# Small buffers moved behind the large ones in SBUF, in an attention and mixture-of-experts kernel

## The diff under test

Nine small buffers move to the end of the list of declarations. Their sizes for each partition are: table_probe 4 bytes, stage_sb 32, neg_max, row_sum and row_inv 16 each, gate_bc 256, shared_bc and unshared 32 each, coef 288. All other buffers have sizes that are multiples of 512 bytes, and after the change each of them begins at 128 modulo 512 bytes. No instruction is changed.

```diff
         bias = sb("bias", [P, B, S])
-        table_probe = sb("table_probe", [P, 1])
-        stage_sb = sb("stage_sb", [1, B], I32)
         qT = [sb(f"qT{i}", [P, DT, S]) for i in range(2)]
         kT = [sb(f"kT{i}", [P, DT, S]) for i in range(2)]
         probs = [sb(f"probs{i}", [P, ST, S]) for i in range(2)]
         probsT = sb("probsT", [P, ST, S])
-        neg_max = sb("neg_max", [P, 2, ST])
-        row_sum = sb("row_sum", [P, 2, ST])
-        row_inv = sb("row_inv", [P, 2, ST])
         acc = sb("acc", [P, DT, B * S])
         x1hi = sb("x1hi", [P, DT, B * S], F32R)
         x1lo = sb("x1lo", [P, DT, B * S], F32R)
-        gate_bc = sb("gate_bc", [P, B * E])
-        shared_bc = sb("shared_bc", [P, B])
-        unshared = sb("unshared", [P, B])
-        coef = sb("coef", [P, (E + 1) * B])
         up_in = sb("up_in", [P, 2 * DT, F])
...
         y = [sb(f"y{i}", [P, 2, D]) for i in range(2 * NB)]
+        table_probe = sb("table_probe", [P, 1])
+        stage_sb = sb("stage_sb", [1, B], I32)
+        neg_max = sb("neg_max", [P, 2, ST])
+        row_sum = sb("row_sum", [P, 2, ST])
+        row_inv = sb("row_inv", [P, 2, ST])
+        gate_bc = sb("gate_bc", [P, B * E])
+        shared_bc = sb("shared_bc", [P, B])
+        unshared = sb("unshared", [P, B])
+        coef = sb("coef", [P, (E + 1) * B])
```

## The computation

```python
def attention(query, key, value, braak_embed, braak_stages):
    q = query + braak_embed[braak_stages][..., None]     # added along d as a column
    attn = softmax(einsum('bsd,btd->bst', q, key))
    return einsum('bst,btd->bsd', attn, value)

def experts(h, gating_probs, sg, Wg, Wu, Wd, Sg, Su, Sd):
    g = einsum('bsd,edf->ebsf', h, Wg)
    u = einsum('bsd,edf->ebsf', h, Wu)
    outs = einsum('ebsf,efd->ebsd', silu(g) * u, Wd)
    expert = einsum('be,ebsd->bsd', gating_probs, outs)
    shared = einsum('bsf,fd->bsd', silu(h @ Sg) * (h @ Su), Sd)
    return (1.0 - sg) * expert + sg * shared             # sg: one number for each b

x = x + attention(x, fside, fside, braak_embed, itok)    # B, S, D = 8, 256, 256
x = x + experts(x, fside_Bx8, condB[:, None, None], Wg, Wu, Wd, Sg, Su, Sd)   # E, F = 8, 1024
```

## The kernel as it stood

| | before |
|---|---|
| median of three runs, us | 1265.81 |
| lowest and highest run, us | 1264.86, 1266.85 |
| span of the profiled execution, us | 1262.9 |
| HBM read and written, MB | 35.69, 2.10 |
| TensorE's share of the chain that ended last | 98% |
| mean granted clock of TensorE | 1.000 |

### One profiled run, no edit

How to read it: one execution, slowest core, us unless ns; L and a number is a source line. 1 busy time by engine, 2 the same in 40 slices (tenths; PEclk the granted TensorE clock), 3 DMA queues, 4 the chain that set the end, 5 groups by cost and what they waited for, 6 DMA issues and landing times.

```text
span 1262.9 us, 14613 instructions
## 1 busy us (share of the span) xinstructions
PE 1252.3 (99%) x5440; PEld 1015.0 (80%) x5440; DVE 673.2 (53%) x1217; ACT 271.6 (22%) x507; POOL 5.8 (0%) x17
## 2 busy tenths in 40 slices
PE   8999999999999999999999999999999999999998
PEld 6888888888888888888888888888888888888886
DVE  4754465446544564456444644465445644564443
ACT  4611131112211221123111311131112211231111
POOL 1000000000000000000000000000000000000000
PEclk9999999999999999999999999999999999999999
DMA  7320002000200020001100020002000200000001
GB/s 227 107 100 1 1 1 100 0 0 0 100 0 0 0 100 0 0 0 60 40 0 0 0 100 0 0 0 100 0 0 0 100 0 0 0 0 1 17 17 34
DMA packets 25298, 38.00 MB, mean 30 GB/s; under 512 B 1266, under 2 KB 20978, under 8 KB 25282
## 3 DMA queue, kind: packets, MB, share of 16 engines
q1 hardware_dynamic: 24928, 36.97, 8.5%
q0 software_dynamic: 352, 0.82, 0.2%
q10 hardware_dynamic: 2, 0.00, 0.0%
HBM read 35.69 MB, written 2.10 MB: 30 GB/s over the span
## 4 chain that ended last, share of the span: by engine, by line
PE 98%; DVE 1%; ACT 0%; DMA 0%; SPq 0%; issue 0%; DVEq 0%
PE bank L276 64%; PE bank L286 31%; PE bank L246 1%; PE bank L266 1%; DMA bias<-in_L_cond_braak_embed 0%; PE bank L321 0%; PE bank L254 0%; PE bank L230 0%; PE bank L236 0%; SPq L161 0%; DVE acc L480 0%; DVE h L492 0%; ACT L386 0%; DVE acc L507 0%; ACT x1hi L382 0%
## 5 line engine op out<-in xcount | busy, mean ns | idle before, releaser
L276 PE MATMUL bank<-x1hi,up_lo 128*128 128x512 f32 x1152 | 457.9, 397 | 0.0
L276 PE MATMUL bank<-x1hi,up_hi 128*128 128x512 f32 x1152 | 456.4, 396 | 0.0
L276 PE MATMUL bank<-x1lo,up_hi 128*128 128x512 f32 x1152 | 455.0, 395 | 0.8 <-DVE h L492 0.8
L492 DVE TENSOR_TENSOR h<-bank,silu 128x512 f32<-128x512 f32 x288 | 199.1, 691 | 363.4 <-PE bank L276 359.8
L386 ACT ACTIVATE silu<-bank 128x512 f32<-128x512 f32 x288 | 173.1, 601 | 810.8 <-PE bank L276 810.7
L276 PEld LDWEIGHTS bank<-x1lo,up_hi 128*128 128x128 f32 x1152 | 216.4, 188 | 52.5 <-issue 0.9
L276 PEld LDWEIGHTS bank<-x1hi,up_hi 128*128 128x128 f32 x1152 | 217.4, 189 | 50.9
L276 PEld LDWEIGHTS bank<-x1hi,up_lo 128*128 128x128 f32 x1152 | 216.4, 188 | 50.5
L286 PE MATMUL bank<-h_hi,down_hi 128*128 128x512 f32 x576 | 225.8, 392 | 0.0
L286 PE MATMUL bank<-h_hi,down_lo 128*128 128x512 f32 x576 | 225.2, 391 | 0.0
L286 PE MATMUL bank<-h_lo,down_hi 128*128 128x512 f32 x576 | 225.2, 391 | 0.0
(11 more groups left out here) (41 smaller groups left out, 151.7 us busy)
## 6 DMA issues: line engine op xcount, KB each, us to landing
up_in<-in_L_cond_Wg SPq DMA_DIRECT2D x7, 1024.0 KB, 4.8
up_in<-in_L_cond_Wu SPq DMA_DIRECT2D x7, 1024.0 KB, 7.0
down_in<-in_L_cond_Wd SPq DMA_DIRECT2D x7, 1024.0 KB, 9.4
xn<-in_x SPq DMA_DIRECT2D x8, 256.0 KB, 4.6
kn<-in_fside_BxSxS SPq DMA_DIRECT2D x8, 256.0 KB, 4.8
vn<-in_fside_BxSxS SPq DMA_DIRECT2D x8, 256.0 KB, 4.3
out<-y SPq DMA_DIRECT2D x8, 256.0 KB, 2.2
up_in<-in_L_cond_Wg SPq DMA_DIRECT2D x4, 256.0 KB, 3.2
```

Source lines behind the costliest of these rows:

```text
L276: last = pe.matmul(ps[j % 2][:, :], w[:, at + d, f * P:(f + 1) * P], a[:, d, n * BLK:(n + 1) * BLK], start=(d == 0 and k == 0), stop=(d == ...
L492: dve.tensor_tensor(h[j % 2][:, :], u_ps[j % 2][:, :], silu[j % 2][:, :], ALU.mult).then_inc(h_done, 1)
```

## Forecast, written ahead of the run

TensorE was taken to bound the kernel, with no work added or removed. Most weight went to no effect, against 11 us faster (1254 us) or 6 us slower (1272 us); the forecast was 1265.0 us, range 1254 to 1269 us.

## Measured

Run time went down by 2.3%.

The kernel after takes 1236.11 us (median of four runs, 1235.73 to 1236.91) against 1265.34 us before (also four runs now, 1264.52 to 1266.85), a ratio of 0.9774 with a 95% interval of 0.9763 to 0.9786: 29.2 us faster.

The account below looks back on a forecast made before the run.

Parts of the forecast that it names:

- TensorE's pace sets the time: Whole kernel: TensorE busy 1252.3 us of the 1262.9 us span, expert part streaming without a gap, one matmul every 231 ns.
- the comparison: Expert part before the change: twelve up matmuls at 233 ns each against six down ones at 230 ns, a 3 ns difference.
- the size of the effect: Up matmuls: if the whole difference came from where x1hi and x1lo start, 3456 x 3.3 ns = 11 us, giving 1254 us.
- the weighing: Whole kernel: chances 0.33 for faster by over 0.2%, 0.52 for within 0.2%, 0.15 for slower by over 0.2%.
- no effect: Expert-part matmuls: the start address of operands does not change their pace; most weight, 0.52 for within 0.2%.
- The rival for slower: Down matmuls fall to the up ones' pace as engine streams meet more often: 1728 x 3.3 ns = 6 us, 1272 us; 0.15.

## Looking back

### Why the prediction was wrong

**The main cause.** The gain comes from the distance in SBUF between the moving operands x1hi and x1lo and the weights that TensorE loads for its matmuls. Before, x1hi and x1lo began at 288 modulo 512 bytes and the weights at 384, because the gate buffers stood between them; after, both begin at 128. With x1hi and x1lo alone put at 128 in the kernel before, 256 modulo 512 bytes from the weights, the kernel took 1236.13 us, all of the gain; with those two alone moved back to 288 in the kernel after, it took 1264.64 us, none of it. That it is the distance and not the start is shown by two more runs: with the weights alone moved by 160 bytes the kernel took 1270.61 us, and with every large buffer moved by those 160 bytes 1236.55 us.

**What the prediction had right.** It said that TensorE's pace sets the time, and that the change can act only through the places of operands. The granted clock was 1.00 in the stretches of both traces, no engine's work changed, and TensorE's idle time stayed at 10.6 us of the span before and 10.9 us after. It also suspected x1hi and x1lo, cut off from the weights by the gate buffers. But it looked at where these operands start, and named the place of the weights only as a reason to doubt the comparison; the runs show that the weights' place is one half of the cause.

**The step that failed: the size of the effect.** A step has twelve up matmuls (moving x1hi or x1lo, 3456 in all) and six down matmuls (moving h_hi or h_lo, 1728 in all). The prediction took the down matmuls (230 ns) as the undisturbed pace and the up matmuls (233 ns) as the disturbed ones, and so priced the most that the change could give at 11 us, which was also the lower end of its range, 1254 us. The yardstick was itself disturbed. Of the six down matmuls of a step the first three took 0.70 us and the last three 0.68 us in the trace before (702.55 to 703.25 to 703.93 us); the undisturbed pace is 226.7 ns, and the last three already had it. With it the sum is 3456 x 6.7 ns for the up matmuls and 1728 x 3.3 ns for the down ones, 23 + 6 = 29 us; the time fell by 29.2 us. The slow pace runs on into later matmuls, whose own operands lie well: with h_hi and h_lo alone misplaced, the first nine up matmuls behind the down ones took 2.08 us, against 2.04 us at 226.7 ns each.

**The second step that failed: the weighing.** The larger part of the chance, 0.52, went to no effect, on the ground that the up and down matmuls also differ in what VectorE and ScalarE do meanwhile and in how the weights lie. The first half of that ground didn't hold, and the trace before spoke against it. From 300 to 400 us VectorE was busy for 54.33 us and ScalarE for 20.00 us, and 433 matmuls ran; from 600 to 700 us the two were busy for less, and again 433 ran. In a short stretch in which both rest and no DMA runs, the three matmuls from 702.08 to 702.78 us took 0.70 us, the slow pace. Both stretches in the trace before (busy us of PE, PEld, DVE, ACT and POOL, then the granted clock, the DMA share and GB/s):

```profile
702.11:702.82 0.71, 0.71 (x5) 0.57 (x4) 0.00 (x0) 0.00 (x0) 0.00 (x0) 1.00 0.00 0
600.00:700.00 100.00, 100.00 (x433) 80.95 (x432) 48.74 (x86) 15.41 (x27) 0.00 (x0) 1.00 0.04 12
```

A pace that doesn't follow the other engines' load points to something fixed in the program, such as addresses.

**The rival for slower.** The prediction's way to slower, 1272 us, was that buffers with one common remainder make the streams of the engines meet more often. It went the other way: with one common remainder for all large buffers, 128 or 288, a step took the fast 4.08 us in both cases.

**What the Trainium skill says of it.** The page SBUF — State Buffer, in its section on who interferes with whom, lists two independent read ports of TensorE, one for the moving operand and one for the weight loads, and says that TensorE and ScalarE never wait on anyone. Read as a promise that the two streams never slow each other, that differs from the runs: a matmul went from 226.7 to 233 ns when only the place of the weights was changed. The measurement decides.

**What stays open.** What the two streams meet at inside SBUF or TensorE isn't shown; the runs show only that the distance sets the pace. Distances of 0 and 256 modulo 512 bytes were fast, 64 (1254.31 us for x1hi and x1lo), -96 and 160 slow. As -96 and 160 differ by 256, only three remainders modulo 256 were tried: 0, 64 and 160. A distance of 128 wasn't tried, nor any other type or width of matmul than float32r with 512 columns. Nor was it found why the slow pace runs on into matmuls whose operands lie well: three of them in the kernel before, nine with h_hi and h_lo misplaced, all six down matmuls with x1hi and x1lo moved by 64 bytes.

### What to carry to other kernels

Where matmuls follow each other without a gap and each loads new weights, try placing the moving operands and the weights a multiple of 256 bytes apart (0 and 256 modulo 512 were the fast distances here), and read the pace from start to start: here 226.7 ns against 233 ns. Small buffers between large ones were enough to spoil it, so put them at the end, or pad. When a group of matmuls serves as the undisturbed yardstick, check first that it is uniform within itself.

### What was not expected of the hardware

- A change of nothing but places in SBUF moved a kernel that TensorE bounds by 2.3%, at the same granted clock of 1.00.
- The weight loads' busy total hardly moved, from 1015.0 to 1014.3 us, while the time fell by 29.2 us. The slow pace hardly shows in a weight load's own duration; it shows in the starts of the matmuls.
- A misplaced operand slows matmuls that don't read it: x1hi and x1lo alone moved by 64 bytes brought the down matmuls, which read h_hi and h_lo, to 232 ns each, above the 230 ns of the up ones.
